# Opening without a barrier and with the rows second, and another order of global attention's products

**Profile.** How to read it: one execution, slowest core, us unless ns; L and a number is a source line. 1 busy time by engine, 2 the same in 40 slices (tenths; PEclk the granted TensorE clock), 3 DMA queues, 4 the chain that set the end, 5 groups by cost and what they waited for, 6 DMA issues and landing times.

```text
span 1547.8 us, 40438 instructions
## 1 busy us (share of the span) xinstructions
PE 1341.3 (87%) x15456; PEld 1025.9 (66%) x15520; DVE 1121.0 (72%) x2252; ACT 1056.1 (68%) x2301; POOL 1208.6 (78%) x1224
## 2 busy tenths in 40 slices
PE   3899999999999999867888888959779998889686
PEld 2576767666666666656777777747567776777565
DVE  2677777777777777757788788737468888788466
ACT  2687777777777777636667667739457777677487
POOL 2586979797979787977888788937578888888477
PEclk7999999999999999989999999979889999999798
DMA  6487787877777777814444544320024545553301
GB/s 173 86 150 140 138 138 137 137 137 137 137 138 137 137 139 136 154 29 69 102 78 77 79 78 73 80 53 14 1 49 80 75 77 74 82 84 74 63 15 55
DMA packets 502139, 147.57 MB, mean 95 GB/s; under 512 B 481554, under 2 KB 493372, under 8 KB 501948
## 3 DMA queue, kind: packets, MB, share of 16 engines
q1 hardware_dynamic: 498858, 144.20, 52.1%
q10 hardware_dynamic: 3090, 0.78, 0.2%
HBM read 8.40 MB, written 2.10 MB: 7 GB/s over the span
## 4 chain that ended last, share of the span: by engine, by line
POOL 24%; PE 15%; issue 6%; ACT 4%; DMA 4%; DVE 3%; SPq 1%; POOLq 0%; ACTq 0%; DVEq 0%
POOL lparts L568 6%; POOL work L586 5%; DMA lpt<-lparts 4%; POOL work L604 4%; POOL work L574 3%; PE bank L309 2%; PE quad L1563 2%; PE bank L311 2%; PE bank L310 2%; POOL big L643 1%; PE bank L1583 1%; PE bank L1611 1%; PE quad L309 1%; DVE mid L1031 1%; PE quad L310 1%
## 5 line engine op out<-in xcount | busy, mean ns | idle before, releaser
L476 POOL TENSOR_TENSOR parts<-prob,parts 128x1280 f16<-128x1280 f32 x128 | 336.6, 2630 | 94.7 <-ACT parts L707 79.3
L731 ACT ACTIVATE prob<-quad,negmax 128x128 f32<-128x128 f32 (+3 forms) x512 | 242.2, 533 | 58.6 <-DVE negmax L1037 48.7
L1037 DVE TENSOR_REDUCE negmax<-quad 128x2 f32<-128x256 f32 (+3 forms) x256 | 210.5, 822 | 95.3 <-PE quad L1447 94.0
L707 ACT ACTIVATE mid<-bank 128x512 fp32r<-128x512 f32 x192 | 115.3, 601 | 163.3 <-PE bank L311 86.8
L1563 PEld LDWEIGHTS quad<-big 64*128 64x128 f32 x3072 | 176.3, 188 | 27.1 <-issue 27.1
L1444 PE MATMUL quad<-mid 64*128 64x128 f32 (+3 forms) x1536 | 188.4, 350 | 1.1 <-ACT prob L731 0.9
L1563 PE MATMUL quad<-big 64*128 64x128 f32 x3072 | 185.3, 274 | 0.0
L568 POOL TENSOR_TENSOR lparts<-lprob,lparts 128x512 f16<-128x512 f32 x128 | 148.5, 1161 | 25.5 <-ACT lparts L707 25.5
L309 PEld LDWEIGHTS wide<-va_hi,pt 128*128 128x128 f16 x1280 | 116.9, 98 | 61.3 <-DMA pt<-parts 40.1
L1031 DVE TENSOR_TENSOR mid<-bank,mid 128x512 fp32r<-128x512 f32 x192 | 131.9, 687 | 33.1 <-ACT mid L707 30.7
L586 POOL TENSOR_TENSOR work<-work 128x1024 f32<-128x1024 f32 x64 | 152.8, 2388 | 0.2
(11 more groups left out here) (209 smaller groups left out, 3766.1 us busy)
## 6 DMA issues: line engine op xcount, KB each, us to landing
vsh<-lva SPq DMA_DIRECT2D x112, 130.0 KB, 2.4
pt<-parts SPq DMA_TRANSPOSE x128, 5.0
lpt<-lparts SPq DMA_TRANSPOSE x128, 3.1
out<-xf SPq DMA_DIRECT2D x8, 256.0 KB, 2.3
stage<-in_L_ffn_wqkv SPq DMA_DIRECT2D x2, 768.0 KB
hs<-xf SPq DMA_DIRECT2D x10, 127.0 KB
hs<-xf ACTq DMA_DIRECT2D x6, 127.0 KB
stage<-in_L_ffn_w SPq DMA_DIRECT2D x2, 341.0 KB
```

What stands on the lines that cost most here:

```text
L476: pool.tensor_tensor(parts[g % 3][:, SCORES:], prob[g % 4][:, :], parts[g % 3][:, 0:SCORES], ALU.subtract).then_inc(p_lo, 1)
L731: ex = act.activation(prob[(2 * q + e) % 4][:, SO[j]:SO[j] + SW[j]], bank[2 * (n % 2) + e][:, 0:SW[j]], ACT.Exp, bias=negmax[:, q % 2, j, ...
L1037: dve.tensor_reduce(negmax[:, q % 2, j, :], two[:, :, 0:SW[j]], AX.X, ALU.max, negate=True).then_inc(s_max, 1)
```

**Timings so far.**

| what | value |
|---|---|
| median time | 1554.22 us |
| profiled execution: time, span | 1549.64 us, 1547.8 us |
| busy share of the span: PE, POOL, DVE, ACT | 87%, 78%, 72%, 68% |
| mean granted clock of TensorE | 0.952 |
| TensorE busy, 0 to 50 us | 24.47 us, granted clock 0.73 |
| TensorE busy, 300 to 400 us | 94.73 us, granted clock 1.00 |

**Task.**

```python
def _L0_attn_ref(x, w_q, w_k, w_v, w_o):
    q = jnp.einsum('ntc,hdc->nhtd', x, w_q)
    k = jnp.einsum('ntc,hdc->nhtd', x, w_k)
    v = jnp.einsum('ntc,hdc->nhtd', x, w_v)
    a = jnp.einsum('nhtd,nhsd->nhts', q, k) / jnp.sqrt(jnp.asarray(dk, x.dtype))
    a = jnp.where(mask[None, None], jnp.asarray(-jnp.inf, a.dtype), a)   # causal
    a = jax.nn.softmax(a, axis=-1)
    y = jnp.einsum('nhts,nhsd->nthd', a, v)
    return y.reshape(y.shape[0], y.shape[1], -1) @ w_o

x = x + _layernorm(_L0_attn_ref(_layernorm(x), w_q, w_k, w_v, w_o))
x = x + _layernorm(_L0_ffn_ref(_layernorm(x), ...))
return x
```

**Change tried.** The barrier goes. The transfers get semaphores of their own and another order: the rows of batch element 0 second, w_q, w_k and w_v next, then the rest of x, then w_o and the band table. w_v, w_o and the two masks are staged in a part of `xf`. The first weights' evictions are interleaved with the first projections, the first normalisation runs on VectorE, and the first two slots are written out by hand. In the other slots the order of the pieces is changed on TensorE, VectorE, ScalarE and GpSimd. No product is added or removed. The declarations of semaphores are left out of the diff.

```diff
         co_ps, co_sb, co_back, c_x = sem("co_ps"), sem("co_sb"), sem("co_back"), sem("c_x")
         d_step, d_root, d_normed, d_out = sem("d_step"), sem("d_root"), sem("d_normed"), sem("d_out")
 
-        def hold(eng, semaphore, value):
-
-            eng.wait_ge(semaphore, value)
-            eng.sem_inc(held, 1)
-
-        def barrier(eng, n):
-
-            eng.drain().then_inc(phase, 1)
-            hold(eng, phase, n * 5)
-
         def three(pe, acc, left, right, start=True, stop=True):
 
             pe.matmul(acc, left[0], right[0], start=start, stop=False)
...
 
         raw_q = stage[:, 0:H * DK].rearrange("p (g c) -> p g c", g=PAIRS)
         raw_k = stage[:, H * DK:2 * H * DK].rearrange("p (g c) -> p g c", g=PAIRS)
-        raw_v = sq[:, :].rearrange("p (g c) -> p g c", g=PAIRS)
-        raw_o = qk[0][:, :].rearrange("p (g c) -> p g c", g=PAIRS)
-        raw_causal, raw_band = rot_b[:, 0:P], rot_b[:, P:3 * P]
+        spare = xf[:, 0:BATCH * NT, :].rearrange("p j c -> p (j c)")
+        raw_v = spare[:, 0:H * DK].rearrange("p (g c) -> p g c", g=PAIRS)
+        raw_o = spare[:, H * DK:2 * H * DK].rearrange("p (g c) -> p g c", g=PAIRS)
+        raw_causal, raw_band = spare[:, 2 * H * DK:2 * H * DK + P], spare[:, 2 * H * DK + P:2 * H * DK + 3 * P]
 
         raw_qkv = stage[:, 0:3 * INNER]
...
 
         @block.sync
         def _(sp):
-            sp.dma_start(ident[:, :], ident_c).then_inc(s_qk, 16)
-            sp.dma_start(raw_q, w_q.rearrange("(g a) d c -> (a d) g c", a=2)).then_inc(s_qk, 16)
-            sp.dma_start(raw_k, w_k.rearrange("(g a) d c -> (a d) g c", a=2)).then_inc(s_qk, 16)
-            sp.dma_start(raw_v, w_v.rearrange("(g a) d c -> (a d) g c", a=2)).then_inc(s_weights, 16)
-            sp.dma_start(raw_o, w_o.rearrange("(g p) c -> p g c", p=P)).then_inc(s_weights, 16)
-            sp.dma_start(raw_causal, causal_c).then_inc(s_const, 16)
-            sp.dma_start(raw_band, band_c).then_inc(s_const, 16)
+            sp.dma_start(ident[:, :], ident_c).then_inc(s_ident, 16)
             sp.dma_start(x1[:, 0:NT, :], x[0:1].rearrange("b (j p) c -> p (b j) c", p=P)).then_inc(s_x0, 16)
+            sp.dma_start(raw_q, w_q.rearrange("(g a) d c -> (a d) g c", a=2)).then_inc(s_q, 16)
+            sp.dma_start(raw_k, w_k.rearrange("(g a) d c -> (a d) g c", a=2)).then_inc(s_k, 16)
+            sp.dma_start(raw_v, w_v.rearrange("(g a) d c -> (a d) g c", a=2)).then_inc(s_v, 16)
+            sp.dma_start(raw_causal, causal_c).then_inc(s_causal, 16)
             sp.dma_start(x1[:, NT:BATCH * NT, :], x[1:BATCH].rearrange("b (j p) c -> p (b j) c", p=P)).then_inc(s_x, 16)
+            sp.dma_start(raw_o, w_o.rearrange("(g p) c -> p g c", p=P)).then_inc(s_o, 16)
+            sp.dma_start(raw_band, band_c).then_inc(s_band, 16)
             sp.dma_start(rope[:, 0, :, :, :], rope_cos_c.rearrange("(j p) a d -> p j a d", p=P)).then_inc(s_rope, 16)
             sp.dma_start(rope[:, 1, :, :, :], rope_sin_c.rearrange("(j p) a d -> p j a d", p=P)).then_inc(s_rope, 16)
-            barrier(sp, 1)
 
             def load(l, part):
 
...
                 sp.dma_start(out[b:b + 1].rearrange("o (j p) c -> p (o j) c", p=P),
                              x1[:, NT * b:NT * b + NT, :]).then_inc(s_out, 16)
 
+            sp.wait_ge(pre_pe, 4)
             for part in range(PARTS):
                 load(0, part)
             for g in range(HEADS_A):
...
             def out_root(b):
                 a_root(e_step, 4 * NT * b + 4 * NT, mv, vare, rstd, e_rstd, 2 * b + 2)
 
+            pool.wait_ge(pre_pool, 1)
             first_root(0)
-            first_norm(0, range(NT))
+            for n in range(2):
+                pool.memset(vva[n][0][:, :, :, DK:VROW], 1.0).then_inc(ones_ready, 1)
+                pool.memset(vva[n][1][:, :, :, DK:VROW], 0.0).then_inc(ones_ready, 1)
             for p in ASLOTS:
                 for q in pair_at(p, -1):
+                    a_high(2 * q + 1)
                     a_low(2 * q)
-                    a_high(2 * q + 1)
                     a_low(2 * q + 1)
-                for q in pair_at(p, 0):
-                    a_high(2 * q)
                 if p == -1:
                     first_root(1)
                     first_norm(1, range(NT))
                     add_back(b - 1)
                 if 0 <= b < BATCH - 2 and s == 7:
                     first_norm(b + 2, (2, 3))
+                for q in pair_at(p, 0):
+                    a_high(2 * q)
 
             def a_last_norm(step):
 
...
             def copy(dst, src):
                 return act.activation(dst, src, ACT.Copy)
 
-            act.wait_ge(s_qk, 48)
+            act.wait_ge(s_ident, 16)
             copy(ident16[:, :], ident[:, :]).then_inc(pre_act, 1)
-            act.wait_ge(s_const, 32)
-            act.wait_ge(s_weights, 32)
-            copy(causal[:, :], raw_causal).then_inc(pre_act, 1)
-            copy(band[:, :, :, :], raw_band.rearrange("p (a n) -> p a n", a=2)[:, :, None, :].to_broadcast([P, 2, LPAIRS, P])).then_inc(pre_act, 1)
-            copy(wog[0][:, :, :], raw_o).then_inc(pre_act, 1)
-            for n in range(4):
+
+            def first_weights(n):
+
                 act.wait_ge(pre_pe, n + 1)
-                act.activation(wqk[n // 2][0][:, 512 * (n % 2):512 * (n % 2) + 512], bank[n], ACT.Copy,
-                               scale=DK ** -0.5 if n < 2 else 1.0).then_inc(pre_act, 1)
-            for n in range(2):
-                act.wait_ge(pre_pe, n + 5)
-                copy(wv[0][:, 512 * n:512 * n + 512], bank[4 + n][:, :]).then_inc(pre_act, 1)
-            barrier(act, 1)
+                if n < 4:
+                    act.activation(wqk[n // 2][0][:, 512 * (n % 2):512 * (n % 2) + 512], bank[n], ACT.Copy,
+                                   scale=DK ** -0.5 if n < 2 else 1.0).then_inc(pre_act, 1)
+                else:
+                    copy(wv[0][:, 512 * (n - 4):512 * (n - 4) + 512], (bank[4], wide[:, 0:T])[n - 4]).then_inc(pre_act, 1)
 
             def a_exp(q, j):
                 n = NT * q + j
...
                     for b in batch_at(s, -4):
                         d_norm(b)
 
+            first_weights(0)
+            first_weights(1)
             a_turned(("x", 0))
-            for p in ASLOTS:
+            first_weights(2)
+            first_weights(3)
+            a_qk(0, 0)
+            first_weights(4)
+            first_weights(5)
+            act.wait_ge(s_causal, 16)
+            copy(causal[:, :], raw_causal).then_inc(pre_act, 1)
+            a_qk(0, 1)
+            a_turned(("v", 0, 0))
+            a_exp(0, 0)
+            a_turned(("v", 0, 2))
+            act.wait_ge(s_o, 16)
+            copy(wog[0][:, :, :], raw_o).then_inc(pre_act, 1)
+            act.wait_ge(s_band, 16)
+            copy(band[:, :, :, :], raw_band.rearrange("p (a n) -> p a n", a=2)[:, :, None, :].to_broadcast([P, 2, LPAIRS, P])).then_inc(pre_act, 1)
+            for p in ASLOTS[2:]:
+                for q in pair_at(p, -1):
+                    a_high(2 * q)
+                for q in pair_at(p, 1):
+                    a_qk(q, 0)
                 for use in turned_v(p):
                     a_turned(use)
-                for q in pair_at(p, 1):
-                    a_qk(q, 0)
                 for q in pair_at(p, -1):
-                    a_high(2 * q)
+                    a_high(2 * q + 1)
                 for use in turned_x(p):
                     a_turned(use)
                 for q in pair_at(p, 0):
                     a_exp(q, 1)
+                for use in turned_back(p):
+                    a_tail(use[1])
                 for q in pair_at(p, 1):
                     a_qk(q, 1)
-                for q in pair_at(p, -1):
-                    a_high(2 * q + 1)
+                for q in pair_at(p, 0):
+                    a_exp(q, 2)
                 for use in turned_y(p):
                     a_turned(use)
-                for use in turned_back(p):
-                    a_tail(use[1])
                 for q in pair_at(p, 0):
-                    a_exp(q, 2)
                     a_exp(q, 3)
                 for q in pair_at(p, 1):
                     a_exp(q, 0)
...
                         feed_slot(l, s)
         @block.vector
         def _(dve):
-            dve.wait_ge(s_weights, 32)
-            dve.wait_ge(pre_act, 4)
-            dve.tensor_tensor(wog[1][:, :, :], raw_o, wog[0][:, :, :].bitcast(F32), ALU.subtract).then_inc(pre_dve, 1)
-            for n in range(4):
-                dve.wait_ge(pre_act, n + 5)
+            def first_weights(n):
+
+                dve.wait_ge(pre_act, n + 2)
                 here = slice(512 * (n % 2), 512 * (n % 2) + 512)
-                dve.scalar_tensor_tensor(wqk[n // 2][1][:, here], bank[n], DK ** -0.5 if n < 2 else 1.0,
-                                         wqk[n // 2][0][:, here].bitcast(F32), ALU.mult, ALU.subtract).then_inc(pre_dve, 1)
-            for n in range(2):
-                dve.wait_ge(pre_act, n + 9)
```

(129 more changed lines are left out.)

**Estimate beforehand.** The prediction took TensorE as the loop's limit, busy 94.73 to 96.58 us of every 100 us, and the opening as wholly on the path: 1554.2 - 17 - 10 = 1527 us, 8 times in 10 between 1511 and 1542.

**Outcome.** New time over old: 0.9739, so faster.

The kernel takes 1514.11 us (median of 4 runs, 1505.7 to 1516.38) against 1553.8 us of the kernel before beside it (1550.31 to 1554.25): ratio 0.9739, interval 0.9699 to 0.978, 39.7 us less.

A forecast was written before the change was run, and what follows sets the result against it.

The forecast's parts named there:

- the opening's term: Opening: rows loaded second, their normalisation running while weights arrive; first scores at about 21 us, some 17 us earlier.
- it lies wholly on the path: Opening: the whole gain of some 17 us was claimed to shorten the path.
- The fear that ScalarE would wait for w_o and the band table: Opening: the 17 us could shrink where ScalarE waits for these, loaded behind the large load of x; no size given.
- The loop's term: Slot loop of global attention: the new order saves 10 us, out of a ceiling of 24 us of TensorE's waits.
- 24 us of listed waits: Global attention, 100 to 600 us: TensorE's waits of 14.0, 7.0 and 2.6 us, taken as the loop's ceiling.
- moving the turn back to the slot's end: Slot loop: part of the new order; 7.0 us of waits stood on the low part of y ahead of this turn.
- scores that wait for exponentials: Slot loop: scores 1 and 2 back to back wait 0.8 us in 64 slots, 51 us, about 1578 us; slower: 0.05.

**Why the prediction was right in direction and range, and too small in size.**

The prediction was 1554.2 - 17 (opening) - 10 (loop) = 1527 us, between 1511 and 1542 us. Measured were 1514.11 us, 39.7 us less than before instead of 27, and 3 us inside the lower end of the range. The opening and the new order of the loop gave about 20 us each: with the new opening and the old loop the kernel took 1535.29 us. The range held because the opening's term was nearly right and the loop's error, about 10 us, fitted into it; most of the loop's gain came from TensorE's busy time, which the prediction had put at nothing.

**The opening was right in size, and its named reason is a part of it.** The claim was that it lies wholly on the path and that loading the rows second lets their layer norm run while the weights arrive. The first scores start at 18.31 us instead of 38.86 us, where about 21 us was forecast. The new opening with the old slot loops took 1535.29 us against 1555.06 us: 19.8 us of gain (13.5 to 24.3 by the interval), where 17 was forecast. In the profiled execution its lead, by how much it is ahead of the kernel before at the same place, was 14.2 to 16.1 us from the fourth pair of heads on. With the rows' work put behind the weights, and still no barrier, the first scores came at 27.46 us: the overlap gives 9.15 us of the 20.55 us. The other 11.4 us are the weights' own path, 6.0 us shorter without w_o and the masks ahead of it, and a quicker way from the statistics to the first scores. The prediction did not count the clock: over the projections ahead of the first scores the granted clock was 0.50 before, the lower of TensorE's two levels, and 1.00 from 15 us to the first scores with the change, which is at most some 3 us of the 20.55 us, an estimate from the groups' durations at either level. The fear that ScalarE would wait for w_o and the band table did not come true: no idle time stands before its copies of them, which start at 20.57 and 21.52 us, ahead of the second exponentials, and take 2.0 us together. The lead shrinks from 21.0 us at the first pair to 19.0 us at the fourth; whether by these copies or by the clock, 0.80 from 20 to 40 us, is not shown.

**The loop's term was mis-sized: 10 us forecast, about 20 us measured** (1535.29 to 1514.11 us; 60 slots of 9.52 against 9.18 us, a slot being the work of one pair of heads). The step that failed is the one that took 24 us of listed waits as all that TensorE could win, because it was busy for the remaining 95%. The listed waits fell by 5.5 us only from 100 to 600 us, from 23.6 to 18.1 us: the wait on the transposed probabilities from 14.0 to 6.3 us, as hoped, but moving the turn back to the slot's end won nothing, since the waits around the turns rose from 7.0 to 10.3 us. The busy time fell instead: by the windows from 100 to 600 us TensorE was busy 95.3% of a slot of 9.53 us before, 9.08 us, and 96.4% of 9.18 us after, 8.84 us, for the same products. Over 60 slots that is 14 us of busy time and 7 us of waits. The Trainium skill says in Perfetto Trace Analysis, section Identifying the Most-Contended Engine, that the share of matmul busy time is no good measure of how near TensorE is to its limit. The trace agrees: the share rose from 95.3 to 96.4% while the work per slot took 0.24 us less busy time.

**The main cause in the loop is which product stands behind which.** A group of three float32 products over 512 columns that follows a product of 16-bit values (the mask, or the product with v) starts its second product 0.31 to 0.34 us after the first; behind another such group it is 0.22 to 0.24 us. (Behind turns of float32 values over 128 columns it is 0.32 us too, so the kind of values alone is not it.) Before, all four such groups of a slot followed 16-bit products; with the change two stand directly behind another. With these groups pulled apart again, and scores 1 and 2 left side by side, a slot in which TensorE hardly waits took 8.91 to 8.95 us instead of 8.67 to 8.70 us, and the kernel 1527.54 us, 13.4 us more, though its listed waits were 14.8 us and so below the 18.1 us. Two distances shorter by 0.08 to 0.1 us make most of the 0.24 us. No wait is listed for this, so neither the chain nor the waits could show it; the distances between starts do.

**The new orders of the other engines are needed to get it.** The prediction named scores that wait for exponentials as the strongest way to a slower kernel. It is real, but was priced too high: with TensorE's new order alone in the loop the kernel took 1533.82 us, which can't be told from the 1535.29 us of the opening alone, and TensorE waited 18.4 us on exponentials from 100 to 600 us, 0.35 us per slot where 0.8 was named. With the other engines' new order as well it is 1.2 us. The reverse mix, TensorE's old order with the others' new one, took 1545.13 us, worse than all old. One part of the others' order was tried singly: the casts of probabilities put back cost 6.6 us. Which of VectorE's and ScalarE's moves keeps the exponentials in time was not taken apart.

**A part of the lead is gone at the end, and the same loss stands in other executions.** In the two profiled executions the lead is 41.95 us at the thirteenth subtraction on the probabilities on GpSimd in local attention, 37.2 us six such subtractions later and 34.3 us at the end. Between the two, both kernels run the same 370 products; by windows, before and after:

```profile
764.57:795.92 31.35, 27.85 (x370) 22.69 (x373) 25.61 (x52) 22.12 (x55) 27.72 (x34) 1.00 0.48 91
```

```profile
722.62:758.72 36.10, 32.30 (x370) 27.06 (x373) 25.85 (x52) 22.27 (x55) 27.74 (x34) 0.86 0.47 81
```

The granted clock is 1.00 in one and 0.86 in the other, and TensorE's busy time grows by 4.45 us, nearly all of the 4.75 us. Of the eight profiled kernels, which share this code, three took 31.35 to 31.39 us for the stretch at a clock of 1.00, two of them with the new opening and a new loop, and five took 35.6 to 36.1 us at 0.86, one of them with the old loop. So the loss doesn't follow the change; what sets it off is not shown. The rest of the loss was not followed.

**What to carry to other kernels.**

Time that TensorE counts as busy is not time that it needs: compare the distances between the starts of equal products in different places, and try groups of one kind directly behind one another. An order that is better for one engine may give nothing until the engines that feed it follow; try the orders together as well as singly. In an opening, load early what has a long way to the first product, even if it isn't the largest load, and do its work while the rest arrives. Compare two stages by single profiles only with the granted clock of both beside them.

**What the runs showed of the hardware that was not expected.**

A float32 group over 512 columns loses about 0.09 us (0.31 against 0.22 us from its first product to its second) when it follows a product of 16-bit values, with no gap in the record, and as much behind turns of float32 values over 128 columns (0.32 us, six cases). So the kind of values alone isn't the reason. In all these cases the load for the group's first product starts only 0.03 us ahead of that product, and 0.23 us ahead behind another group; why it starts late is not shown, since the shape and the operand loaded change together there. Putting two score groups of 64 rows side by side gave nothing of its own.
